# One program instead of three: attention, expert stage and last stage without a meeting of all engines between them

## The chip, the cores and the metric

The kernel runs on one core of one Trainium2 chip. That core has five engines with a queue of their own: PE (TensorE, matrix products), DVE (VectorE), ACT (ScalarE), POOL (GpSimd) and SP (SyncE, which here only issues DMAs). They order themselves by semaphores. The metric is the device time of the whole kernel in microseconds; lower is better.

## What is computed

```python
h = tok(x, channel_weights)          # 16x16 patches summed, 12 channels -> 192: (64 images, 196 tokens, 192)
h = h + attn(layernorm(h))           # 12 heads, softmax kernel features: exp(q.P - |q|^2/2 - max)
h = h + ffn(layernorm(h))            # 8 experts, the 2 best of each token

def ffn(x):                          # gate_scores = x @ Wg; top 2, softmax over the two
    hid = gelu(x @ W1[e] + b1[e])    # 192 -> 384
    y = hid @ W2[e] + b2[e]          # 384 -> 192
    return sum of the two y, weighted by the two probabilities
```

All in float32, with 64 x 196 = 12,544 tokens.

## The kernel before

The kernel is written with semaphores by hand, in three blocks (`nc.Block()`), each with a program for every engine. At the end of a block every engine drains (it waits until its own work is finished) and then all meet; none starts the next block before.

**Block 1, attention.** SP streams the images in; DVE and ACT pool them. Then a loop over the 64 images (`image(b, s)` in each engine's program) computes attention, and `project` on PE and `rows` on ACT leave the result of each image in `h2`. DVE takes the layer norm statistics (`statistics`). For groups of 16 token columns DVE also chooses the experts (`gate`) and builds tables (`table`) which say at which row of a DRAM buffer `slots_d` each tile of 512 tokens of one expert begins. POOL writes the tokens there, one indirect DMA for each of the two experts and each token column (`scatter`, L477). `SENT` = 105 of the 128 columns are sent in block 1, the other 23 during the expert stage. The first 28 tiles (`EARLY`) use columns 0 to 95 only.

**Block 2, expert stage.** 57 tiles: 48 of 512 tokens and 9 of 256. For each, SP reads the table (`place`, two value loads) and loads tokens (`load_x`, L1628), W1 (`load_w1`) and b1, W2, b2 (`load_w2`), with two buffers of each. DVE normalises the tokens (`centred`, L1829), PE transposes them (`turn`, L1692 and L1694), ACT and DVE split them and W1 into a high and a low part (`highs` L1777, `weight_high` L1787, `turned` L1839, `weight_low` L1855), PE forms the hidden layer with five matmuls for each of three parts (`hidden`, L1710 to L1714), ACT takes Gelu (`tile`, L1766), PE forms the output (`output`, L1723), DVE adds b2 (`results`), ACT weights (`weighted`, L1758), POOL writes the rows to `y_d` by indirect DMA (`send`, L1929). Before its first `send`, POOL clears part of `xtr` (L1916) and the buffer `fill` (L1918) and sets four columns in it (L600).

**Block 3, last stage.** 32 groups: SP loads both results of 4 token columns (L1963), DVE adds them and `h2` (L1980, L1985), ACT sends the sum out.

The buffers of the stages share memory: `xin`, `b1t`, `b2t`, `hid`, `ys` of the expert stage and `yin`, `yo` of the last stage lie in `work`, over the attention buffers `ek`, `sq`, `eqt`, `at`; `w1t`, `w2t` and `fill` lie in `us32`, over the channel rows of images 0 to 60. PSUM banks are shared too.

The order on each engine is the order in which the code is written; nothing is scheduled by a planner.

Of the kernel before, what the change touches and what calls it, by code (L numbers as in the profile page):

```python
# [19 lines left out]
ALU = mybir.AluOpType  # L20
ACT = mybir.ActivationFunctionType
AX = mybir.AxisListType
F32 = mybir.dt.float32
# [11 lines left out]
D = 192  # L35
# [68 lines left out]
def vit_block(nc, x, cw, w_qkv, w_proj, b_proj, proj, wg, w1, b1, w2, b2, out):  # L104
    with ExitStack() as ctx:
# [539 lines left out]

        with nc.Block() as block:

            @block.sync
            def _(sp):
# [38 lines left out]
                for s in range(PSL):  # L688
                    sp.wait_ge(pad_out[s], 16 * SPARE // PSL)

            @block.gpsimd
            def _(pool):
# [148 lines left out]
                pool.wait_ge(tables, 7)  # L841
                for b in range(GB - 2, B):
# [19 lines left out]
                    for n in rows[1:]:  # L862
                        if n % GT == 0:
                            pool.wait_ge(gate_d, GSTEPS * (n // GT + 1))
                        scatter(pool, n)

# [206 lines left out]

            @block.vector
            def _(dve):

# [224 lines left out]

            @block.tensor
            def _(pe):

# [311 lines left out]

        with nc.Block() as block:

            @block.sync
            def _(sp):  # L1620
                def place(n):

                    return (sp.value_load(where[0:1, bass.ds(n, 1)], min_val=0, max_val=XROWS - ST),
                            sp.value_load(where[0:1, bass.ds(n + TILES, 1)], min_val=0, max_val=NE - 1))

                def load_x(row, s, nq=SQ):

                    sp.dma_start(xin[:, s, 0:nq, :], slots_d[bass.ds(row, 128 * nq), :].rearrange("(p q) n -> p q n", q=nq))\  # L1628
                      .then_inc(x_ld[s], 16)

                def load_w1(e, s):
                    rows = w1[bass.ds(e, 1)].rearrange("a k n -> (a k) n")
                    sp.dma_start(w1t[:, s, 0:HID], rows[0:128, :]).then_inc(w1_ld[s], 16)
                    for half in range(2):
                        sp.dma_start(w1t[DB * half:DB * half + DB, s, HID:2 * HID], rows[128:D, :]).then_inc(w1_ld[s], 16)

                def load_w2(e, s):
                    sp.dma_start(b1t[:, s, :], b1[bass.ds(e, 1)].rearrange("a (m p) -> (a p) m", p=128),
                                 allow_slow_non_contiguous=True).then_inc(w2_ld[s], 16)
                    sp.dma_start(w2t[:, s, :, :], w2[bass.ds(e, 1)].rearrange("a (m p) n -> (a p) m n", p=128))\  # L1640
                      .then_inc(w2_ld[s], 16)
                    sp.dma_start(b2t[:, s, :], b2[bass.ds(e, 1)].to_broadcast([128, D]))\
                      .then_inc(w2_ld[s], 16)
# [6 lines left out]
                def tiles(first, last):  # L1650
                    with sp.Fori(first // 2, last // 2) as i:
                        for s in range(2):
                            row, e = place(2 * i + s)

                            sp.wait_ge(ypr_done, 4 * i + 2 * s - 2)
                            sp.sem_inc(begun, 1)
                            load_x(row, s)
                            sp.wait_ge(w1_lo, 4 * i + 2 * s - 2)
                            sp.sem_inc(begun, 1)
                            load_w1(e, s)  # L1660

                            sp.wait_ge(ys_b, 2 * i + s - 1)
                            sp.sem_inc(begun, 1)
                            load_w2(e, s)

                tiles(2, EARLY)
                sp.wait_ge(tab_d, TABLED[1])
                for s in range(XSL):
                    sp.wait_ge(hb_out[s], 32 * (NT // XSL))
                for s in range(FSL):  # L1670
                    sp.wait_ge(fill_out[s], 16 * NE // FSL)
                tiles(EARLY, ETILES)
                sp.wait_ge(tab_d, TABLED[2])
                for n in range(ETILES, TILES):
                    row, e = place(n)
                    sp.wait_ge(ypr_done, 2 * n - 2)
                    load_x(row, n % 2, blocks(n))
                    sp.wait_ge(w1_lo, 2 * n - 2)
                    load_w1(e, n % 2)
                    sp.wait_ge(ys_b, n - 1)  # L1680
                    load_w2(e, n % 2)

            @block.tensor
            def _(pe):
# [67 lines left out]
            @block.scalar  # L1752
            def _(act):
                def weighted(n, s):

                    act.wait_ge(ys_b, n + 1)
                    for q in range(blocks(n)):
                        act.activation(ys[:, s, q, :], ys[:, s, q, :], ACT.Copy, scale=ypr[:, s, q, 1:2])\  # L1758
                           .then_inc(ys_done, 1)

                def tile(n, i, s, first=False):
                    act.wait_ge(w2_ld[s], 48 * i + 48)
                    w = 128 * blocks(n)
                    for m in range(3):
                        act.wait_ge(hid_ps, 3 * n + m + 1)
                        act.activation(hid[:, m, 0:w], (p_qk, p_m, p_qd[:, 0, :])[m][:, 0:w], ACT.Gelu,  # L1766
                                       bias=b1t[:, s, m:m + 1]).then_inc(hid_done, 1)
                        if m == 0 and not first:
                            weighted(n - 1, 1 - s)

                def highs(n, first=False):

                    act.wait_ge(xt_ps, n + 1)
                    if not first:
                        act.wait_ge(hid_ps, 3 * n)
                    w = 128 * blocks(n)
                    act.copy(xtr[:, 0, 0, 0:w], p_kd[:, 0, 0:w]).then_inc(xt_hi, 1)  # L1777
                    act.copy(xtr[0:DB, 0, 1, 0:w], p_kd[0:DB, 1, 0:w]).then_inc(xt_hi, 1)
                    act.wait_ge(xt_hi, 3 * n + 2)
                    act.copy(xtr[DB:2 * DB, 0, 1, 0:w], xtr[0:DB, 0, 1, 0:w].bitcast(F32)).then_inc(xt_hi, 1)  # L1780

                def weight_high(n, i, s, first=False):

                    act.wait_ge(w1_ld[s], 48 * i + 48)
                    if not first:
                        act.wait_ge(hid_ps, 3 * n)
                    act.copy(w1r[:, 0, :], w1t[:, s, :]).then_inc(w1_hi, 1)  # L1787

                weight_high(0, 0, 0, first=True)
                highs(0, first=True)  # L1790
                tile(0, 0, 0, first=True)
# [239 lines left out]
```

## Time and profile before

| | us |
|---|---|
| median of 3 runs | 1595.42 |
| lowest and highest | 1593.99, 1595.9 |
| the profiled execution, device time | 1596.2 |
| its span (first to last instruction) | 1594.4 |
| last matmul of attention ends | 993.4 |
| first load of the expert stage | 1005.0 |
| last DMA of the expert stage is issued | 1495.3 |
| first load of the last stage | 1507.1 |

The profile is one execution. Its views used here: the busy time of each engine in a stretch, the instructions in order of time, the rows of one line with their durations, and the waits. PE, DVE, ACT and POOL stand for the engine, and a q behind the name (POOLq, SPq) for its sequencer, which waits, branches and issues DMAs. A time in square brackets behind an instruction is how long its engine sat idle before it, and what ended that. Over the whole span PE is busy 71%, DVE 71%, ACT 50% and POOL 40%.

### The profile page before, as it was taken

To read this page: it belongs to the slowest core of one execution; us is meant where nothing else is said; L and a number is where in the kernel's file an instruction comes from. 1 tells how busy PE (TensorE), PEld (TensorE's weight loads), DVE (VectorE), ACT (ScalarE), POOL (GpSimd) and SP (SyncE) were. 2 spreads that over 40 slices of the span, in tenths; PEclk is the share of its full clock that TensorE was granted. 3 is DMA by queue.
4 is the path that set the end of the run, shared out by engine and by line. 5 is a ranking of instruction groups with operands and counts; after the bars stand their busy time and mean duration, and the time that the engine had idled before them with its cause. 6 is when DMAs were issued, how large, how long until landed. Compare 5 with 4: busy or idle time off the path is not lost. (4 is left out here: it accounts for less than half of the span.)

```text
span 1594.4 us, 27588 instructions
## 1 busy us (share of the span) xinstructions
PE 1134.7 (71%) x7812; PEld 926.7 (58%) x7812; DVE 1138.5 (71%) x2559; ACT 795.1 (50%) x2218; POOL 639.6 (40%) x677
## 2 busy tenths in 40 slices
PE   0303234254779999999999998599999999998300
PEld 0203123042458777878778776488888888887300
DVE  5685988989657878788787886377665655655276
ACT  1423323233136666666666665366666666665200
POOL 6000000000013257777777777265676544443100
PEclk9999999999999999999999999799999999999755
DMA  9999999998000111111111111466777665666398
GB/s 378 426 425 375 406 398 424 368 421 302 4 1 2 53 59 39 42 39 39 41 37 42 39 39 49 119 194 194 235 224 218 190 191 180 189 176 191 109 352 328
DMA packets 145346, 300.50 MB, mean 188 GB/s; under 512 B 53377, under 2 KB 112723, under 8 KB 134515
## 3 DMA queue, kind: packets, MB, share of 16 engines
q1 hardware_dynamic: 101404, 243.82, 42.8%
q0 software_dynamic: 22608, 41.29, 7.8%
q10 hardware_dynamic: 21255, 14.48, 2.9%
q8 instruction: 33, 0.54, 0.1%
q14 instruction: 46, 0.38, 0.1%
HBM read 241.65 MB, written 57.50 MB: 188 GB/s over the span
## 5 line engine op out<-in xcount | busy, mean ns | idle before, releaser
L1083 DVE TENSOR_REDUCE h<-h 128x14 f32<-128x3584 f32 x63 | 244.5, 3881 | 74.6 <-DMA h<-in_x_dram 74.6
L1929 POOL DMA_INDIRECT y_d<-work x210 | 205.0, 976 | 224.5 <-ACT work L1758 175.9
L477 POOL DMA_INDIRECT slots_d<-h,work x256 | 251.8, 984 | 68.2 <-issue 63.1
L887 ACT ACTIVATE h<-h 128x256 f32<-128x256 f32 x294 | 117.5, 400 | 230.0 <-DMA h<-in_x_dram 132.4
L1723 PE MATMUL p_qt<-us,work 128*128 128x192 f32 x1260 | 218.3, 329 | 15.9 <-issue 15.8
L1723 PEld LDWEIGHTS p_qt<-us,work 128*128 128x128 f32 x1260 | 203.2, 190 | 29.4 <-issue 29.4
L819 POOL TENSOR_TENSOR work<-work 98x528 f32<-98x528 f32 x128 | 136.3, 1065 | 144.9 <-ACT work L989 87.4
L1839 DVE TENSOR_TENSOR xtr<-p_kd,xtr 128x512 fp32r<-128x512 f32 (+1 forms) x114 | 68.2, 640 | 116.3 <-ACT xtr L1777 116.0
L1535 PE MATMUL p_qt<-kuw,work 128*98 128x104 f32 x1536 | 149.6, 255 | 1.2 <-ACT work L999 1.2
L1535 PEld LDWEIGHTS p_qt<-kuw,work 128*98 128x98 f32 x1536 | 147.5, 167 | 2.8 <-ACT kuw L972 1.3
L1766 ACT ACTIVATE work<-p_qk,work 128x512 f32<-128x512 f32 (+1 forms) x57 | 37.5, 657 | 156.0 <-PE p_qk L1714 153.6
L999 ACT ACTIVATE work<-p_qt 88x392 f32<-88x392 f32 x192 | 90.5, 487 | 11.0 <-PE p_qt L1502 10.5
L984 ACT ACTIVATE work<-p_kd,kmx 98x528 f32<-98x528 f32 x128 | 89.5, 700 | 0.0
L1222 DVE TENSOR_REDUCE qm<-p_qd 98x12 f32<-98x528 f32 x128 | 89.3, 698 | 0.2 <-PE p_qd L1484 0.2
L1217 DVE TENSOR_REDUCE ss<-work 98x24 f32<-98x384 f32 x128 | 70.5, 550 | 24.1 <-ACT work L980 23.3
L786 POOL COPY work<-work 98x384 bf16<-98x384 bf16 (+1 forms) x5 | 3.7, 736 | 206.6 <-DVE work L1169 206.6
L1414 PE MATMUL p_qd<-w,us 128*112 128x264 bf16 x112 | 38.2, 444 | 66.2 <-DVE h L1183 66.2
L1019 ACT CAST us<-p_qd 36x196 f32 (+1 forms) x64 | 20.1, 314 | 121.3 <-PE p_qd L1555 121.3
L1758 ACT ACTIVATE work<-work 128x192 f32<-128x192 f32 x210 | 78.3, 445 | 3.0 <-DVE work L1869 3.0
L1829 DVE TENSOR_SCALAR work<-work 128x192 f32<-128x192 f32 x210 | 67.3, 382 | 16.9 <-DMA work<-slots_d 16.9
L638 POOL DMA_DIRECT2D work<-pooled_d x4 | 2.7, 674 | 185.0 <-DMA pooled_d<-h 142.8
L1370 PE MATMUL p_qk<-h,work 12*98 12x12 f32 x192 | 33.9, 316 | 59.3 <-DMA work<-pooled_d 59.3
(287 smaller groups left out, 2843.4 us busy)
## 6 DMA issues: line engine op xcount, KB each, us to landing
h<-in_x_dram SPq DMA_DIRECT2D x84, 1792.0 KB, 13.1
work<-slots_d SPq DMA_DIRECT2D x48, 400.0 KB, 3.7
work<-y_d SPq DMA_DIRECT2D x64, 294.0 KB
us<-in_L_ffn_W_dram SPq DMA_DIRECT2D x57, 288.0 KB
us<-in_L_ffn_W_dram SPq DMA_DIRECT2D x57, 192.0 KB
us<-in_L_ffn_W_dram SPq DMA_DIRECT2D x114, 96.0 KB
out_dram<-work ACTq DMA_DIRECT2D x32, 294.0 KB
work<-in_L_ffn_b_dram SPq DMA_DIRECT2D x57, 96.0 KB
```

Of the source, the lines that this page charges most:

```text
L477: pool.indirect_dma_start(out=slots_d[:, :], out_offset=bass.IndirectOffsetOnAxis(ap=hbi[:, k, n:n + 1], axis=0), in_=h2v[:, n, :], in_off ...
L819: pool.tensor_tensor(e, e, d.unsqueeze(3).to_broadcast([HT, 2, NH // 2, M]), ALU.mult)\
L887: op = act.activation(part[:, j], part[:, j], ACT.Copy, accum_out=strips[:, r % RING, 3, j:j + 1])
L984: act.activation(ek[:, s, t, :, 0:HALF], p_kd[0:HT, :, 0:HALF], ACT.Exp, bias=kmx[0:HT, 2:3]).then_inc(ek_done, 1)
L999: act.activation(eqt[0:PM, s, 2 * r:2 * r + 2, :], p_qt[0:PM, r % 2, 0:2 * TOK].rearrange("p (a t) -> p a t", a=2), ACT.Exp).then_inc(eq_d ...
L1083: dve.tensor_reduce(strips[:, r % RING, s, :], xt[:, s, :].rearrange("p (k j l) -> p j k l", k=PATCH, l=PATCH), AX.XY, ALU.add).then_inc(p ...
L1217: dve.tensor_reduce(ss[:, s, t, :], sq[:, t, :].rearrange("p (h d) -> p h d", d=HD), AX.X, ALU.add)\
L1222: dve.tensor_reduce(qm[:, s, t, :].rearrange("p (g h) -> p g h", g=2), p_qd[0:HT, :, 0:HALF].rearrange("p g (h m) -> p g h m", m=M), AX.X, ...
L1535: mm = pe.matmul(p_qt[0:HT, 1, col:col + WIN], eqt[:, s, p, HT * t:HT * t + HT], kuw[:, s, at0:at0 + WIN], start=(p == 0), stop=(p == PAIR ...
L1723: mm = pe.matmul(p_qt[:, q // 2, D * (q % 2):D * (q % 2) + D], hid[:, m, 128 * q:128 * q + 128], w2t[:, s, m, :], start=(m == 0), stop=(m ...
L1758: act.activation(ys[:, s, q, :], ys[:, s, q, :], ACT.Copy, scale=ypr[:, s, q, 1:2])\
L1929: pool.indirect_dma_start(out=y_d[:, :], out_offset=bass.IndirectOffsetOnAxis(ap=ydst[:, s, q:q + 1], axis=0), in_=ys[:, s, q, :], in_offs ...
```

## The change

The two inner block ends go. What followed them on each engine now follows directly in the same program. No instruction of DVE or ACT changes; their code is moved as it is. What orders the stages now:

```diff
 # SP, at the end of the attention program
+                sp.wait_ge(tab_d, TABLED[0])
+                sp.wait_ge(g_ps, B - 2)
+                firsts = [place(s) for s in range(2)]
+                for s in range(2):
+                    load_w1(firsts[s][1], s)
+                for s in range(XSL):
+                    sp.wait_ge(hb_out[s], 32 * (GT * (NG - 2) // XSL))
+                sp.wait_ge(att_ps, B)
+                for s in range(2):
+                    load_x(firsts[s][0], s)
+                for s in range(2):
+                    load_w2(firsts[s][1], s)
-        with nc.Block() as block:
...
-                for s in range(2):
-                    row, e = place(s)
-                    load_x(row, s)
-                    load_w1(e, s)
-                    load_w2(e, s)
 # SP, behind the last tile
-        with nc.Block() as block:
...
+                for n in range(TILES, TILES + 2):
+                    sp.wait_ge(ys_out[n % 2], landed(n, n // 2))
                 for s in range(YSL):
                     load(s, s)
 # POOL, ahead of image GB - 2 = 6
                 pool.memset(pad[:, :, :, :], 0.0).then_inc(tables, 1)
                 pool.wait_ge(tables, 7)
+                pool.memset(xtr[DB:2 * DB, 1, 1, :].bitcast(F32), 0.0).then_inc(xt_blank, 1)
+                pool.wait_ge(xt_blank, 1)
 # POOL, behind the last scatter of attention
-                pool.memset(xtr[DB:2 * DB, 1, 1, :].bitcast(F32), 0.0).then_inc(xt_blank, 1)
-                pool.wait_ge(xt_blank, 1)
+                pool.wait_ge(g_ps, B - 2)
                 pool.memset(fill[:, :, :, :], 0.0).then_inc(tables, 1)
 # PE, ahead of the first hidden layer
                     if first:
                         pe.wait_ge(xt_blank, 1)
+                        pe.wait_ge(h2_done, B)
```

`g_ps` counts images whose `project` is finished, `att_ps` images whose attention matmuls are finished, `hb_out` the scatters that have landed, `ys_out` the rows of `y_d` that have landed, `h2_done` the images copied to `h2` by ACT. `B` is 64.

SP between attention and the expert stage, before. The first two rows are the end of the loop that loads channel rows (`ats`); a TENSOR_LOAD is a value load of the table, an ISA a register instruction.

```order
L684 COMPARE_AND_BRANCH
L646 UNCONDITIONAL_BRANCH [waits pad_out1,pad_out0]
L1619 UNCONDITIONAL_BRANCH [waits barrier_Pool_Activation_PE_DVE_SP_release]
L1623 TENSOR_LOAD where
L1623 ISA x2
L1624 TENSOR_LOAD where
L1624 ISA x2
L1628 ISA
L1628 DMA work<-slots_d 128x800
L1633 ISA
L1633 DMA us32<-in_L0_ffn_W1_dram 128x384
```

And now:

```order
L687 COMPARE_AND_BRANCH
L696 TENSOR_LOAD where [waits tab_d,g_ps,pad_out1,pad_out0]
...
L697 TENSOR_LOAD where
...
L706 DMA us32<-in_L0_ffn_W1_dram 128x384
L708 ISA
L708 DMA us32<-in_L0_ffn_W1_dram 64x384 x2
...
L701 ISA [waits hb_out3,hb_out2,att_ps,hb_out1,hb_out0]
L701 DMA work<-slots_d 128x800
L701 ISA
```

The wait for the barrier is gone; both tiles' table entries are read and both tiles' W1 loaded first, under a wait for image 62, and the tokens (L701) come behind a wait for the last attention matmul.

POOL at the same place, before: the last scatters of attention, then the block end.

```order
L477 DMA slots_d<-h2,work 108544x200 [waits hb_out0]
L477 DMA slots_d<-h2,work 108544x200
L646 UNCONDITIONAL_BRANCH
L1914 UNCONDITIONAL_BRANCH [waits barrier_Pool_Activation_PE_DVE_SP_gather]
L1916 MEMSET xtr 64x512
L1918 MEMSET us32 128x3200 [waits xt_blank]
L600 CAST us32<-work 128x4 [waits tables]
```

And now:

```order
L477 DMA slots_d<-h2,work 108544x200 [waits hb_out0]
L477 DMA slots_d<-h2,work 108544x200
L957 MEMSET us32 128x3200 [waits g_ps]
L600 CAST us32<-work 128x4 [waits tables]
L600 CAST us32<-work 128x4 [waits fill_set] x3
```

The clearing of `fill` follows the last scatter directly, and the clearing of `xtr` has gone to image 6.

## Rows read from the trace of the kernel before

**Rows 1.** Stretches: span, busy of PE, PEld, DVE, ACT, POOL, clock, DMA share, GB/s

```profile
1030.00:1080.00 50.00, 48.42 (x277) 43.42 (x276) 37.13 (x114) 32.17 (x63) 34.22 (x35) 1.00 0.70 207
...
1515.00:1594.00 79.00, 0.00 (x0) 0.00 (x0) 58.46 (x61) 0.00 (x0) 0.00 (x0) 0.50 0.89 342
```

**Rows 2.** First block end, line 646: duration ns min/median/max, first and last start

```profile
L646 POOLq DRAIN  x1: 15871/15871/15871, 986.9 to 986.9; - x1
```

**Rows 3.** In order of time: start us, us, instruction, [idle before <-releaser]; end of attention

```profile
980.15 0.30 SPq L667 DMA_DIRECT2D ats<-pooled_d  x1
...
987.34 2.30 PE L1535 MATMUL p_qt<-kuw,work 128*98 128x104 f32 x24
...
993.38 0.49 ACT L1013 COPY h<-p_m 98x400 f32<-98x400 f32 x1 [1.71 <-PE p_m L1547]
993.91 0.62 DVE L1249 BATCH_NORM_STATS2 bn<-h 98x6 f32<-98x192 f32 x2 [3.42 <-ACT h L1013]
994.58 0.95 POOL L477 DMA_INDIRECT slots_d<-h,work  x1 [0.30 <-issue]
```

**Rows 4.** The same view, first tile of the expert stage

```profile
1003.62 2.77 POOL L1918 MEMSET us<- 128x3200 f32 x1
1005.04 0.36 SPq L1628 DMA_DIRECT2D work<-slots_d  x1
...
1007.92 1.25 DVE L1829 TENSOR_SCALAR work<-work 128x192 f32<-128x192 f32 x4 [13.39 <-DMA work<-slots_d]
...
1008.69 0.35 SPq L1642 DMA_DIRECT2D work<-in_L_ffn_b_dram  x1
...
1009.22 1.11 PE L1692 MATMUL p_kd<-ident,work 128*128 128x128 f32 x4 [15.88 <-DVE work L1829]
...
1010.21 0.56 DVE L1855 TENSOR_TENSOR w1r<-us,w1r 128x384 fp32r<-128x384 f32 x1 [1.05 <-ACT w1r L1787]
...
1013.32 0.96 DVE L1829 TENSOR_SCALAR work<-work 128x192 f32<-128x192 f32 x3 [1.96 <-DMA work<-slots_d]
...
1014.48 1.27 DVE L1839 TENSOR_TENSOR xtr<-p_kd,xtr 128x512 fp32r<-128x512 f32 x2
...
1016.00 0.77 PE L1710 MATMUL p_qk<-xtr,w1r 128*128 128x512 f32 x1 [4.81 <-DVE xtr L1839]
...
1018.85 1.28 ACT L1766 ACT_TABLE_LOAD   x1 [5.92 <-PE p_qk L1714]
...
1023.13 0.59 ACT L1777 CAST xtr<-p_kd 128x512 fp32r<-128x512 f32 x1 [0.18 <-PE p_kd L1694]
```

**Rows 5.** The same view, second tile

```profile
1026.93 0.53 PE L1710 MATMUL p_qk<-xtr,w1r 128*128 128x512 f32 x1
...
1028.49 0.69 ACT L1766 ACTIVATE work<-p_qk,work 128x512 f32<-128x512 f32 x1 [2.79 <-PE p_qk L1714]
```

**Rows 6.** Stretches of half a microsecond, columns as in group 1

```profile
997.50:998.00 0.50, 0.00 (x0) 0.00 (x0) 0.00 (x0) 0.00 (x0) 0.00 (x0) 0.60 0.00 0
...
1466.00:1466.50 0.50, 0.17 (x2) 0.00 (x0) 0.19 (x1) 0.50 (x3) 0.00 (x0) 1.00 0.46 164
...
1468.50:1469.00 0.50, 0.50 (x4) 0.50 (x4) 0.47 (x5) 0.00 (x0) 0.00 (x0) 0.64 0.83 206
```

**Rows 7.** Token loads, line 1628: time from issue to landing

```profile
DMA to landing us min/median/max: 2.5/3.7/4.7
```

**Rows 8.** In order of time, end of the expert stage and first load behind it

```profile
1495.26 0.96 POOL L1929 DMA_INDIRECT y_d<-work  x1 [0.30 <-issue]
1507.11 21.69 SPq L1963 DMA_DIRECT2D work<-y_d  x22
```

**Rows 9.** Second block end, line 1617, columns as in group 2

```profile
L1617 POOLq DRAIN  x1: 9045/9045/9045, 1497.8 to 1497.8; - x1
```

**Rows 10.** Between the landing of the last rows and the meeting, columns as in group 1

```profile
1497.50:1507.00 9.50, 0.00 (x0) 0.00 (x0) 0.00 (x0) 0.00 (x0) 0.00 (x0) 0.50 0.00 0
```

More of the change, by code:

```diff
@@ new lines, in tiles @@
+                def tiles(first, last):
+                    with sp.Fori(first // 2, last // 2) as i:
+                        for s in range(2):
+                            row, e = place(2 * i + s)
+                            sp.wait_ge(ypr_done, 4 * i + 2 * s - 2)
+                            sp.sem_inc(begun, 1)
+                            load_x(row, s)
+                            sp.wait_ge(w1_lo, 4 * i + 2 * s - 2)
+                            sp.sem_inc(begun, 1)
+                            load_w1(e, s)
+                            sp.wait_ge(ys_b, 2 * i + s - 1)
+                            sp.sem_inc(begun, 1)
+                            load_w2(e, s)
@@ new lines, in _ @@
+                tiles(2, EARLY)
+                sp.wait_ge(tab_d, TABLED[1])
+                for s in range(XSL):
+                    sp.wait_ge(hb_out[s], 32 * (NT // XSL))
+                for s in range(FSL):
+                    sp.wait_ge(fill_out[s], 16 * NE // FSL)
+                tiles(EARLY, ETILES)
+                sp.wait_ge(tab_d, TABLED[2])
+                for n in range(ETILES, TILES):
+                    row, e = place(n)
+                    sp.wait_ge(ypr_done, 2 * n - 2)
+                    load_x(row, n % 2, blocks(n))
+                    sp.wait_ge(w1_lo, 2 * n - 2)
+                    load_w1(e, n % 2)
+                    sp.wait_ge(ys_b, n - 1)
+                    load_w2(e, n % 2)
@@ L691, in _ @@
+                with sp.Fori(1, NT // GG // YSL) as i:
+                    for s in range(YSL):
+                        sp.wait_ge(sum1, YSL * i + s - YSL + 1)
+                        load(YSL * i + s, s)
             @block.gpsimd
@@ new lines, in weight_high, with step @@
+                def weight_high(n, i, s, first=False):
+                    act.wait_ge(w1_ld[s], 48 * i + 48)
+                    if not first:
+                        act.wait_ge(hid_ps, 3 * n)
+                    act.copy(w1r[:, 0, :], w1t[:, s, :]).then_inc(w1_hi, 1)
+                weight_high(0, 0, 0, first=True)
+                highs(0, first=True)
+                tile(0, 0, 0, first=True)
+                highs(1)
+                weight_high(1, 0, 1)
+                def step(n, i, s):
+                    tile(n - 1, i + s - 1, 1 - s)
+                    highs(n)
+                    weight_high(n, i, s)
@@ L1302, in _ @@
+                for s in range(YSL):
+                    group(0, s, first=True)
+                with dve.Fori(1, NT // GG // YSL) as i:
+                    for s in range(YSL):
+                        group(i, s)
             @block.tensor
```

476 lines of the change are left out of this document (204 added, 272 removed).

## The prediction

> **What bounds the kernel now.** I read first how busy the engines are in each stretch, then the two places at which all engines meet. In the expert stage PE is busy 48.42 of 50 us at a granted clock of 1.00; in the last stage the DMA engines have a share of 0.89 and move 342 GB/s [rows 1]. The change adds nothing to either stage and takes nothing from it. Between the stages there is a time in which no engine works, and that is where the change acts.
>
> The rows of the first block end show who is late. POOL's last scatter ends at 994.58 + 0.95 = 995.53 [rows 3], but its DRAIN ends at 986.9 + 15.87 = 1002.8, and no engine can go on before that [rows 2]. So POOL drains for 7.3 us after its last instruction, while PE's last matmul ended before ACT's copy at 993.38, and DVE was done at 993.91 + 0.62 = 994.53 [rows 3]. Only then does SP read the table and load: tokens at 1005.04; DVE starts on them at 1007.92, PE at 1009.22 [rows 4]. The second end has the same shape. The last indirect DMA ends at 1496.22 [rows 8]; POOL waits there until all rows have landed; that wait is over by 1497.8, where its drain of 9.05 us begins [rows 9]. In the stretch 1497.50 to 1507.00 no engine works and the DMA share is 0.00 [rows 10]. The first load of the last stage is issued at 1507.11 [rows 8].
>
> **Part 1: the second meeting goes.** SP now waits for the landing itself (ys_out) and issues its eight loads. POOL passed the same wait between 1497.5, when traffic had ended [rows 10], and 1497.8 [rows 9]; I take 1497.7. The loads read only rows that have landed, and nothing else is awaited. From 1507.11 the gain is 9.4 us. DVE and ACT have been idle for long by then. POOL still drains at the end of the program, beside the last stage of 87.3 us, which covers 9 us. The pace of the last stage is that of its DMAs [rows 1], which don't change, so the gain stays: **9.4 us**. The bounds are 9.6 (SP goes at 1497.5) and 9.0 (it needs 0.3 us more).
>
> **Part 2: the first meeting goes.** I follow the first tile.
> SP passes g_ps >= 62 where it passed it for its last channel rows, at 980.15 [rows 3]. From POOL's drain at 1002.8 [rows 2] to the first load at 1005.04 [rows 4] two value loads took at most 2.2 us; four take at most 4.4. The seven loads of tile 0 are issued from 1005.04 to 1009.04 [rows 4], 0.57 us each, so six W1 loads take 3.4. SP is free at 988.3, and att_ps = 64 comes at 987.34 + 2.30 = 989.64 [rows 3]: SP waits, so the tokens are asked for at 989.8, and 990.3 for tile 1. They land 2.5 to 4.7 us later [rows 7], by 994.5 and 995.0. The scatters they need (columns 0 to 95) were issued before image 61. W1 has been there for long, and W2 is needed only by the output.
> DVE ends its statistics at 994.53 and takes `centred` of tile 0 at once: 994.55, against 1007.92 before. All later steps, with the durations of [rows 4]: `centred` 1.25, to 995.80; PE transposes from 995.85 (two fours of at most 1.11 at the lower clock, to 997.9); meanwhile `weight_low`, two of 0.56, on DVE to 996.98 (ACT can make the high part right behind its copy, which ends at 993.87 [rows 3]); `centred` of tile 1 1.25 to 998.25, where before DVE idled 1.96 us for its tokens [rows 4]; `turned` 1.27 to 999.5; first hidden matmul at 999.7. ACT's three high parts, 0.59 each [rows 4], follow the transposes and end at 999.7 at the latest, so this side path is as long. Before it was 1016.00 [rows 4]: **16.3 us** earlier. It is more than the 13.4 of DVE's start because tile 1's tokens no longer come late, and because W1's high part no longer waits for its load.
>
> **What follows the first tile.** Each later step waits on a tile number: loads on ypr_done, w1_lo and ys_b, the gate, the table and the 23 late scatters stand between fixed tiles. So the rest moves as one piece. POOL: its last scatter, then 2.77 us for `fill` [rows 4] and four small casts, are over by 999.5; its first `send` is needed near 1014. The memset of `xtr`, moved to image 6, is 0.5 us on an engine with more than half of the attention stage free, and I cost it at nothing (bound 0.5). PE's new wait for h2_done is met at 993.87.
>
> **The clock.** Before, the grant was still 1.00 after the last matmul and fell, from 2.4 to 1.2 GHz, in the stretch 997.50 to 998.00 [rows 6]; the first hidden layer, from 1016.00, began at the lower level. Will the shorter pause save that? In the changed kernel PE stands still from 993.4 to 995.85, works 1 to 2 us, and stands still again to 999.7. Late in the expert stage a pause of only 2.2 us (PE stops in the stretch 1466.00 to 1466.50) was followed by a fall at 1468.5 to 1469.0, under full work [rows 6]. That is the nearest row, so I take the first hidden layer at the lower clock as before. Then the path from its start to the next `highs` is as before, 1023.13 - 1016.00 = 7.13 us [rows 4]. If the clock stayed up, ACT's first Gelu would come 1.56 us after the start [rows 5], plus the table load of 1.28 [rows 4], plus three Gelus of 0.6 to 0.7: 4.75 instead of 7.13. Bounds of this term: 0 and +2.4; I take 0.
>
> **The sum.** 9.4 + 16.3 = 25.7 us. The profiled execution has 1594.4 of span and 1.8 around it; 1596.2 - 25.7 = 1570.5. It lay 0.8 above the median of the runs (1595.42), so the median becomes **1569.7**.
>
> **Where the memset may collide.** `fill` is now cleared at 995.6 to 998.4, just when DVE works on the first tile; before, DVE was idle then [rows 4]. No row of before shows a DVE instruction held up by a memset of POOL. If DVE's `centred` of tile 1 had to wait for it, it would start at 998.4 instead of 997.0: the path is 1.4 us longer. If the memset got in ahead of the fourth instruction of `centred` of tile 0 (it starts at 995.49, the memset at 995.55), PE would start 2.8 us later. The Trainium skill, SBUF — State Buffer, section Who interferes with whom, says this would happen: a `tensor_scalar` that runs in the mode with two ports shares them with GpSimd, and whoever comes second waits for the whole instruction. By the page the sum would be 24.3 instead of 25.7. The trace is open on it.
>
> **The rivals.**
> 1. *The memset holds DVE* (above): 25.7 - 1.4 = 24.3, time 1571.1; at worst 22.9, time 1572.5. For it: both instructions work on SBUF at the same moment, and no row excludes it. Against: no row shows it, `centred` is no quicker than an instruction with two operands (1.25 us for 4 x 192 columns, 0.56 for 384 [rows 4]), and POOL may be busy with its scatters until 1002.8, as the drain suggests; then the memset falls into a time when DVE waits for PE.
> 2. *The clock stays up*: 25.7 + 2.4 = 28.1, time 1567.3; with rival 1 1568.7.
> 3. *The meeting was not what the engines waited for*: POOL's 7.3 us before the first meeting might be work which the tokens need. Then tile 0 starts as late as before, only 9.4 us are won, time 1586.0. Against: tiles 0 and 1 need columns 0 to 95 alone, and rows of later ones were issued one after another without a pause.
> 4. *Slower*: the clock stays low deep into the expert stage. PE is the bound there: 48.42 of 50 us for 277 matmuls, which at 8 + 15 + 24 = 47 for each tile is 8.5 us a tile [rows 1]. At half the clock a tile takes up to 17. After 25.7 / 8.5 = 3 tiles the gain is gone, and five tiles at the lower clock give 1612. That needs a clock which doesn't return in 51 us of dense work; before, it was back at 1.00 by 1030, 14 us after the first hidden matmul [rows 1, 4]. The place would be tiles 0 to 4.
>
> **How the numbers follow.** Forecast 0.42, rival 1 0.30, rival 2 0.18, rival 3 and partly lost gains between 1576 and 1592 0.06, rival 4 0.02, others with more gain 0.02. 0.2% (3.2 us) is about what a measurement of this kernel can tell from no change. All but rival 4 lie beyond it on the fast side: faster 0.97, same 0.01, slower 0.02. The range takes in 1567.3 and 1572.5, with the spread of the runs (1.9 us) and the bounds of the small terms (0.4 and 0.5) on either side: 1564.5 to 1576.
>
> **What the profile after would show.** `centred` of tile 0 starts at 994.6, right behind the statistics; the tokens have landed by 994.5; the first hidden matmul is at 999.7 (rival 1: 1001 to 1002.5, with `centred` of tile 1 starting when the memset ends); the next `highs` 7.1 us behind it (rival 2: 4.8); the first load of the last stage within 0.3 us of the landing, at 16.3 + 9.4 us before 1507.1, so 1481.4; from there 87.3 us to the end. I am wrong if SP reaches its token loads after 990, if the tiles of the expert stage have another pace than before, or if the first group of the last stage waits longer for its loads.

## The result and the profile after

| | before | after |
|---|---|---|
| median, us | 1594.7 (4 runs, 1593.66 to 1595.9) | 1572.58 (4 runs, 1571.82 to 1573.1) |
| ratio | | 0.9861, 95% interval 0.9844 to 0.9878 |
| span of the profiled execution | 1594.4 | 1571.3 |

The change wins 22.1 us by the medians, where 25.7 was forecast. The time lies in the range, 2.9 us above the point, where rival 1 put its worst case (1572.5).

The first fence is the changed kernel at the seam between attention and the expert stage, in order of time (start us, us, instruction, idle time before it and its releaser). It answers to [rows 3, 4].

```profile
987.87 0.86 SPq L701 DMA_DIRECT2D work<-slots_d  x2
...
991.76 0.83 ACT L1233 CAST w1r<-us 128x768 fp32r<-128x768 f32 x1
...
991.89 0.62 DVE L1453 BATCH_NORM_STATS2 bn<-h 98x6 f32<-98x192 f32 x2 [3.42 <-ACT h L1139]
992.43 4.48 DVE L1509 TENSOR_SCALAR work<-work 128x192 f32<-128x192 f32 x4
992.57 1.16 POOL L477 DMA_INDIRECT slots_d<-h,work  x1 [0.30 <-issue]
993.73 2.77 POOL L957 MEMSET us<- 128x3200 f32 x1
...
996.96 1.11 PE L1932 MATMUL p_kd<-ident,work 128*128 128x128 f32 x4 [5.63 <-DVE work L1509]
...
998.00 1.25 DVE L1509 TENSOR_SCALAR work<-work 128x192 f32<-128x192 f32 x4
...
1001.19 0.76 PE L1951 MATMUL p_qk<-xtr,w1r 128*128 128x512 f32 x1 [2.26 <-DVE xtr L1519]
...
1003.74 1.28 ACT L1212 ACT_TABLE_LOAD   x1 [3.07 <-PE p_qk L1955]
...
1007.86 0.59 ACT L1223 CAST xtr<-p_kd 128x512 fp32r<-128x512 f32 x1 [0.18 <-PE p_kd L1934]
```

Look at the fourth row. `centred` (four instructions, L1509) follows the statistics at once, so the meeting is gone. But the four take 4.48 us where they took 1.25 before [rows 4] and take 1.25 again for tile 1 at 998.00. The memset of `fill` lies inside, from 993.73 to 996.50. A narrower look at DVE finds the one instruction of the four that was held, the third, of some 0.37 us by itself:

```profile
993.00 3.63 DVE L1509 TENSOR_SCALAR work<-work 128x192 f32<-128x192 f32 x1
```

It ends at 996.63, just behind the memset. PE, which waits for `centred`, shows the same in its bracket: 5.63 us idle.

The second fence is the seam before the last stage, with POOL's drain at the end of its program (duration ns min/median/max, start). It answers to [rows 8, 9].

```profile
1480.20 0.96 POOL L968 DMA_INDIRECT y_d<-work  x1 [0.30 <-issue]
1482.61 19.44 SPq L765 DMA_DIRECT2D work<-y_d  x19
```

```profile
L649 POOLq DRAIN  x1: 9045/9045/9045, 1482.8 to 1482.8; - x1
```

The first load now comes 2.41 us after the start of the last indirect DMA; before it was 11.85 [rows 8]. The drain still takes 9045 ns, as in [rows 9], but lies beside the last stage.

The third is stretches of the changed kernel (span, busy of PE, PEld, DVE, ACT, POOL, clock, DMA share, GB/s), to be held against [rows 1, 6], and the token loads' time to landing, against [rows 7].

```profile
994.00:995.00 1.00, 0.00 (x0) 0.00 (x0) 1.00 (x1) 0.00 (x0) 1.00 (x1) 1.00 1.01 319
995.00:996.00 1.00, 0.00 (x0) 0.00 (x0) 1.00 (x1) 0.00 (x0) 1.00 (x1) 0.71 0.78 233
...
1005.00:1055.00 50.00, 48.68 (x272) 43.48 (x272) 33.99 (x103) 32.68 (x63) 27.46 (x28) 0.99 0.60 172
1491.60:1571.00 79.40, 0.00 (x0) 0.00 (x0) 57.81 (x61) 0.00 (x0) 0.00 (x0) 0.50 0.88 337
```

```profile
DMA to landing us min/median/max: 2.5/3.6/4.9
```

PE fills the expert stage as before and the DMAs fill the last stage as before. The clock still fell from 2.4 to 1.2 GHz before the first hidden layer, at about 995.5.

To compare kernels I cut each profiled execution at four rows: the end of DVE's last statistics (S), the start of ACT's first `highs` of tile 1 (A is the time up to it), the start of POOL's last indirect DMA (B), the first load of the last stage (C), and the end (D). All in us:

| kernel | S | A | B | C | D | span |
|---|---|---|---|---|---|---|
| before | 994.53 | 28.60 | 472.13 | 11.85 | 87.29 | 1594.4 |
| after | 992.51 | 15.35 | 472.34 | 2.41 | 88.69 | 1571.3 |
| difference | -2.02 | -13.25 | +0.21 | -9.44 | +1.40 | -23.1 |

A and C are the change. S is not: over all 14 kernels profiled here it lies between 990.11 and 996.16, the first meeting there or not (991.77 in a kernel that has it). Of the 2.02 us between the two kernels of the table, 1.76 lie within the first of the 64 images (9.77 us from its first attend matmul to that of the next image, 8.01 in after), where nothing was changed. Nor is D the change: it is 89.32 in a kernel with the second meeting and 87.11 in one without. So one profile tells a total to some 6 us only, and A to 0.8 us (it lies between 11.53 and 12.35 in the four kernels that share the seam of experiment 1, experiment 6 among them). The time from S to the first hidden matmul is 4.92 to 4.94 us in the same four. The experiments are read by pieces first and by medians second.

### The profile page after: what moved, and what is told of

Its sections match the earlier page's. It is cut to its first block, busy times and chain, and to the rows that moved or that the text cites. A ratio compares the mean times of both kernels' runs of the same rounds, so it can differ in the third digit from the quotient of the medians.

```text
span 1571.3 us, 27569 instructions
## 1 busy us (share of the span) xinstructions
PE 1130.5 (72%) x7812; PEld 922.9 (59%) x7812; DVE 1142.6 (73%) x2559; ACT 795.1 (51%) x2218; POOL 640.8 (41%) x677
## 4 chain that ended last, share of the span: by engine, by line
PE 53%; DVE 19%; DMA 18%; issue 5%; ACT 3%; SPq 1%; POOL 0%; ACTq 0%; DVEq 0%; POOLq 0%
DMA h<-in_x_dram 13%; PE p_qt L1964 13%; PE p_qt L1844 6%; DVE h L1287 6%; DMA work<-y_d 4%; PE p_m L1854 3%; PE p_m L1822 3%; PE p_m L1856 3%; PE p_qk L1832 2%; PE p_qt L1811 2%; DVE work L369 2%; PE p_qd L1793 2%; DVE h L1387 2%; PE p_kd L1932 1%; PE p_kd L1934 1%
## 5 line engine op out<-in xcount | busy, mean ns | idle before, releaser
L1125 ACT ACTIVATE work<-p_qt 88x392 f32<-88x392 f32 x192 | 90.5, 487 | 10.6 <-PE p_qt L1811 9.9
L1426 DVE TENSOR_REDUCE qm<-p_qd 98x12 f32<-98x528 f32 x128 | 89.3, 698 | 0.2 <-PE p_qd L1793 0.2
L1509 DVE TENSOR_SCALAR work<-work 128x192 f32<-128x192 f32 x210 | 70.8, 398 | 3.8 <-DMA work<-slots_d 3.8
```

The source lines that it names most:

```text
L1125: act.activation(eqt[0:PM, s, 2 * r:2 * r + 2, :], p_qt[0:PM, r % 2, 0:2 * TOK].rearrange("p (a t) -> p a t", a=2), ACT.Exp).then_inc(eq_d ...
L1426: dve.tensor_reduce(qm[:, s, t, :].rearrange("p (g h) -> p g h", g=2), p_qd[0:HT, :, 0:HALF].rearrange("p g (h m) -> p g h m", m=M), AX.X, ...
L1509: dve.tensor_scalar(xin[:, s, q, 0:D], xin[:, s, q, 0:D], xin[:, s, q, W_MEAN:W_MEAN + 1], xin[:, s, q, W_MEAN + 1:W_MEAN + 2], ALU.subtra ...
```

## The experiments

Each was run beside the kernel before on the same chip. "Late fill" is the changed kernel with the first edit below; several others build on it.

**1. The memset of fill waits until DVE is through with the first two tiles' `centred`.**

```diff
                 pool.wait_ge(g_ps, B - 2)
+                pool.wait_ge(xn_done, 2 * SQ)
                 pool.memset(fill[:, :, :, :], 0.0).then_inc(tables, 1)
```

> The changed kernel with one more wait: POOL clears fill only after DVE has done centred of tiles 0 and 1 (xn_done >= 8). In the changed kernel the four centred instructions of tile 0 took 4.48 us instead of 1.25, and POOL's memset of 2.77 us ran in that time. Theory (the memset holds DVE up): the four take 1.25 to 1.3 us again, the first hidden matmul comes 5.2 us after the end of the statistics instead of 8.7, and the time falls by 3.2 to 3.5 us, to about 1569.2. Rival (DVE is held by POOL's last scatters, or its tokens arrive piece by piece): centred stays at 4 us or more and the time stays within 1 us of 1572.6.

Measured: 1569.22 us (5 runs), ratio 0.9838, 0.9821 to 0.9854. The same view as above, of this kernel:

```profile
993.02 0.62 DVE L1454 BATCH_NORM_STATS2 bn<-h 98x6 f32<-98x192 f32 x2 [3.42 <-ACT h L1140]
993.56 1.23 DVE L1510 TENSOR_SCALAR work<-work 128x192 f32<-128x192 f32 x4
...
997.25 2.77 POOL L958 MEMSET us<- 128x3200 f32 x1 [2.34 <-DVE work L1510]
...
998.57 0.77 PE L1952 MATMUL p_qk<-xtr,w1r 128*128 128x512 f32 x1 [2.63 <-DVE xtr L1520]
```

With the memset away, `centred` takes 1.23 us and the first hidden matmul comes 4.93 us after the statistics' end, not 8.68. A falls from 15.35 to 11.69. The memset now lies beside `turned`, which has one operand in PSUM and is not held (1.27 us). So the memset's place cost 3.7 us of A, and the sum without it was right: 28.60 - 11.69 = 16.9, where 16.3 was forecast. Against the changed kernel itself the medians say little, 0.9838 and 0.9861 with intervals that overlap; the comparison on one chip is with experiment 2.

**2. The same memset in eight pieces.**

```diff
-                pool.memset(fill[:, :, :, :], 0.0).then_inc(tables, 1)
+                for n in range(FSL):
+                    for h in range(2):
+                        op = pool.memset(fill[:, n, 2 * h:2 * h + 2, :], 0.0)
+                op.then_inc(tables, 1)
```

> The changed kernel with the memset of fill cut into 8 pieces of 400 columns (0.35 us each) at the same place. Theory with a lock held for one whole instruction: DVE gets in between two pieces, so the four centred instructions lose at most about 0.35 us each, 1.25 becomes 1.6 to 2.7, and the time is 1.8 to 3 us below the changed kernel. Rival (POOL has precedence as long as it has work, or shares the port by rate): centred still takes about 4.5 us, time as the changed kernel.

Measured: 1572.99 us (4 runs), ratio 0.9865, 0.985 to 0.988; on the same chip as experiment 1, so 3.8 us above it.

```profile
992.19 4.75 DVE L1512 TENSOR_SCALAR work<-work 128x192 f32<-128x192 f32 x4
...
993.49 3.05 POOL L959 MEMSET us<- 128x400 f32 x8
```

DVE didn't get in between the pieces: it was held through all eight. Pieces back to back are no cure; a memset at another time is (experiments 1 and 6).

**3 and 4. One meeting put back.** Experiment 3 is the changed kernel with the last stage in a block of its own (SP's waits on `ys_out` back on POOL); experiment 4 is the kernel before with only its second block end removed.

```diff
 # 3, on SP behind the last tile
-                for n in range(TILES, TILES + 2):
-                    sp.wait_ge(ys_out[n % 2], landed(n, n // 2))
...
+        with nc.Block() as block:
 # 4, on SP behind the last tile
+                for n in range(TILES, TILES + 2):
+                    sp.wait_ge(ys_out[n % 2], landed(n, n // 2))
...
-        with nc.Block() as block:
```

> The changed kernel with the second meeting put back, the first still gone. Theory (each meeting costs POOL's drain, and the parts add up): first load of the last stage 11.8 us after the start of the last indirect DMA instead of 2.4, time about 1572.6 + 9.4 = 1582.0, last stage 87.3 or 88.7 us. If the last stage takes 87.3 us with the meeting and 88.7 without, 1.4 us of the second part were given back there; then the time is 1580.6. Rival (the first meeting's removal is worth nothing by itself): 1595.

> The kernel before with the second meeting alone removed. Theory: 1594.7 - 9.4 = 1585.3, or 1586.7 if the last stage is 1.4 us longer without the meeting; the first hidden matmul 21.5 us after the end of the statistics as before. Rival (the last stage is bound by DMAs that start late after any pause): less than 5 us gained.

Measured: experiment 3 1583.08 us (0.992, 0.9905 to 0.9935), experiment 4 1584.86 us (0.9936, 0.9921 to 0.9951). The rows of experiment 3's second seam and its drain:

```profile
1481.02 0.96 POOL L954 DMA_INDIRECT y_d<-work  x1 [0.30 <-issue]
1492.88 1.24 SPq L1959 DMA_DIRECT2D work<-y_d  x3
```

```profile
L649 POOLq DRAIN  x1: 9045/9045/9045, 1483.6 to 1483.6; - x1
```

and POOL's drain in experiment 4, with what waited for it:

```profile
L646 POOLq DRAIN  x1: 15889/15889/15889, 984.2 to 984.2; - x1
```

```profile
1000.29 0.52 POOL L1961 MEMSET xtr<- 64x512 f32 x1 [7.51 <-POOLq L646]
...
1005.57 1.25 DVE L1856 TENSOR_SCALAR work<-work 128x192 f32<-128x192 f32 x4 [13.79 <-DMA work<-slots_d]
```

C is 11.86 with the second meeting and 2.41 without, whatever the first seam does; A is 28.91 with the first meeting in experiment 4, where C is 2.41, and 16.03 without it in experiment 3. The two are independent and add up: by the medians removing the first meeting is worth 11.9 us (experiment 3 against before on its chip, 1594.94), the second 10.1; both together were 22.1 in the main comparison.

**5 and 6. POOL done earlier.** Two more token columns are left for the expert stage, so that POOL's last scatter of attention starts at 988.00, not 994.58. Experiment 5 is the kernel before with it, experiment 6 the changed one.

```diff
-LATE = 3
+LATE = 1
```

> The kernel before with two of the scattered columns (4 of POOL's 12 back-to-back scatters at the end) moved from attention to the expert stage, so that POOL's last scatter ends 5.0 us earlier, at about 990.5, ahead of the other engines' end. Theory (the drain is a time after POOL's last scatter): the meeting ends 5 us earlier, 997.8 instead of 1002.8, time 1594.7 - 5.0 = 1589.7. Rival (the drain is paid from the moment at which all engines are done, or waits for something else): 1594.7, unchanged within 1 us. The two columns are sent in tiles 7 and 8 and later; that costs nothing if POOL's slack there holds.

> The changed kernel with the same two columns moved: POOL's last scatter ends 5.0 us earlier, so the memset of fill is over before DVE starts centred, without any new wait. Theory (the memset holds DVE): as with the late memset, centred of tile 0 takes 1.25 us, time about 1569.2. Rival (something else in POOL's tail holds DVE): 1572.6.

Measured: experiment 5 1606.81 us (1.0081, 1.0064 to 1.0098), experiment 6 1586.08 us (0.9951, 0.9932 to 0.9969). First seam of experiment 5:

```profile
L646 POOLq DRAIN  x1: 13964/13964/13964, 981.9 to 981.9; - x1
```

```profile
996.13 0.52 POOL L1916 MEMSET xtr<- 64x512 f32 x1 [7.18 <-POOLq L646]
```

The drain ends at 995.9, 6.9 us after the last scatter's end at 988.96; in the kernel before it was 7.3. The other engines were done at 991.97. So the drain follows POOL's last indirect DMA, not the other engines, and the seam was shorter by 3.75 us (A 24.85). In experiment 6 the memset came at 990.06, when DVE had nothing to do, and `centred` took 1.23 us: the same as in experiment 1 by another way. Yet both kernels got slower than what they started from, by some 12 to 14 us, where 5.0 and 3.4 less had been forecast. What SP waited for in 30 us around tile 28 (us in total, times, longest), in experiment 6:

```profile
SPq L751 <- DMA slots_d<-h,work: 17.6, 1, 17.6
```

The same line of the kernel before and of the changed one:

```profile
SPq L1671 <- DMA slots_d<-h,work: 0.6, 1, 0.6
```

```profile
SPq L751 <- DMA slots_d<-h,work: 3.2, 1, 3.2
```

Tile 28 is the first that may use all columns, so SP waits there for every scatter. Two more columns make the last scatter two tiles later, and 17.6 us of wait appear. In the changed kernel this wait is 3.2 us instead of 0.6: the step from tile 27 to tile 28 (from one high part of W1 to the next) takes 10.28 us, where the steps beside it take 8.67 and where the same step took 8.66 in the kernel before, so 1.6 us are lost here that the prediction didn't see. What made the scatters late is below, in 9 to 12.

**7. The clock kept up.** Experiment 1 with 18 matmuls into a PSUM bank whose content is not used, around the transposes of tile 0; they compute nothing of the result.

```diff
+                def filler(n):
+                    for k in range(n):
+                        pe.matmul(p_m[:, :], onesb[:, :], w72[:, 0:512], start=True, stop=True)
+                pe.wait_ge(h2_done, B)
+                filler(8)
 # turn of tile 0
+                filler(10)
```

> The changed kernel with the late memset, and 8 + 10 matmuls of 512 columns without any use on PE, ahead of and behind the first transposes, so that PE has no pause. It asks what the clock costs there. Theory: the granted clock stays at 1.00, the five matmuls of a third take 1.13 us instead of 2.27, the next highs come 4.8 us after the first hidden matmul instead of 7.1 (6.7 in the changed kernel), and the time is about 2 us below the kernel with the late memset alone, 1567.3. Rival (the path there is ACT's: table load and Gelus): no more than 0.5 us.

Measured: 1569.54 us (5 runs), ratio 0.9844, 0.983 to 0.9858. Stretches, and ACT from the first table load on:

```profile
993.50:999.00 5.50, 5.03 (x26) 2.50 (x27) 5.43 (x15) 2.33 (x4) 2.86 (x3) 1.00 0.74 204
999.00:1003.60 4.60, 4.54 (x23) 3.62 (x23) 1.89 (x4) 3.10 (x5) 2.27 (x5) 1.00 0.31 79
```

```profile
1000.49 1.28 ACT L1213 ACT_TABLE_LOAD   x1 [2.37 <-PE p_qk L1956]
...
1003.59 0.58 ACT L1224 CAST xtr<-p_kd 128x512 fp32r<-128x512 f32 x1
```

The clock stays at 1.00 (2.4 GHz) and the way from the first hidden matmul (999.01) to the next `highs` is 4.58 us, where rival 2 said 4.75; without the filler it is 6.76. A falls by 2.2 to 9.51. But the median is that of experiment 1, where 2 us less were forecast, so the seam's gain was given back later. In the profile B rises from 470.85 to 477.20. That is more than the medians bear out, because the profiled execution (1573.46) is the slowest of the five. Of the 6.35 us, 3.2 lie in tiles 27 to 29, where SP waits 3.5 us for the scatters (2.9 in experiment 1) and PE's clock is at 1.2 GHz from 1242.5 to 1245.9; 2.8 lie in the last ten tiles.

**8. The loads not ahead.** Experiment 1 with SP's loads of tiles 0 and 1 all behind its wait for the last attention matmul.

```diff
-                firsts = [place(s) for s in range(2)]
-                for s in range(2):
-                    load_w1(firsts[s][1], s)
...
+                    row, e = place(s)
+                    load_x(row, s)
+                    load_w1(e, s)
+                    load_w2(e, s)
```

> The changed kernel with the late memset, and with SP's order of before: table entries, tokens, W1 and W2 of tile 0, then of tile 1, all behind att_ps. It asks what the loads ahead are worth. Expected: the tokens of tile 0 are asked for 2.2 us later than 987.9, land about 993, W1 of tile 0 about 994, tokens of tile 1 are asked for 5.3 us later still and land about 998.5; centred of tile 1 starts 3 us later than with the loads ahead. Time 2 to 4 us above the kernel with the late memset. Rival (the first loads are hidden anyway): equal within 0.5 us.

Measured: 1573.73 us (4 runs), ratio 0.9871, 0.9849 to 0.9892. DVE at the seam:

```profile
996.67 1.25 DVE L1508 TENSOR_SCALAR work<-work 128x192 f32<-128x192 f32 x4 [1.61 <-DMA work<-slots_d]
...
1002.09 1.25 DVE L1508 TENSOR_SCALAR work<-work 128x192 f32<-128x192 f32 x4 [2.06 <-DMA work<-slots_d]
```

DVE waits for tokens at both tiles and A is 16.02 instead of 11.69. The order of the loads (table entries and W1 of both tiles ahead, then the tokens of both) is worth 4.3 us of A, and 4.8 up to the first hidden matmul (9.73 instead of 4.93 behind S); which of the loads counts most was not tested apart. On the same chip it is 4.2 us against experiment 7, which has the filler too.

**9 to 12. What gives the gain back.** Experiment 10 is experiment 1 with the last 16 columns scattered one tile earlier, experiment 9 is experiment 7 with the same. Experiments 11 and 12 are 10 and 9 with 15 more waits on POOL that are all met already.

```diff
 # 9 and 10
-                    elif whole + 2 <= n < whole + 2 + GT:
+                    elif whole + 1 <= n < whole + 1 + GT:
...
-                        scatter(pool, SENT + n - 2)
+                        scatter(pool, SENT + n - 1)
 # 11 and 12, behind the memset of fill
+                for _ in range(15):
+                    pool.wait_ge(tables, 8)
```

> The late fill of the earlier experiment, and the last 16 token rows are each scattered one tile earlier (with the sends of tiles 8 to 23 instead of 9 to 24). The gate of the last group is done at 1077.5 in the changed kernel's trace and tile 8's sends end at 1090.9, so POOL doesn't wait for it. Theory A: tile 28's token loads wait for the last scatters, which POOL's pause of 2 us (346th indirect DMA) makes late; without that wait the cast of W1's high part of tile 28 comes 8.7 us after that of tile 27 (9.36 in the late-fill kernel). Gain 0.6 to 1 us: about 1568.5, and the pause of 2.0 us stays where it is counted in instructions. Theory B: the stretched tile has nothing to do with the scatters: 9.4 us as before, and the time is the same as with the late fill, 1569.2.

> The late fill, the useless matmuls of the earlier experiment that keep the clock up, and the last 16 token rows scattered one tile earlier. Theory A: the 2.2 us which the kept clock had won at the first tile were given back at tiles 28 and 29 (11.27 and 9.91 us instead of 8.7 each), because their loads wait for the last scatters, the slower the more the tiles ahead of them are early. With the scatters early both tiles take 8.7 us again; from the start of the first hidden layer's successor to the last indirect DMA it takes 471 us as in the late-fill kernel, not 477. Time about 1565 to 1567. Theory B: the useless matmuls themselves cost what was given back, or the wait is for something else: 1569.5 as before, tiles 28 and 29 long again.

> The kernel with the late fill and the early scatters, with 15 more waits on POOL behind the fill memset, all on a value that is reached already: no work, but POOL's program is 15 instructions longer from there on. In the kernel without them POOL's last indirect DMA started 2.33 us behind the one before it, with nothing to wait for (0.30 everywhere else). Theory A: this pause belongs to a place in POOL's program (its code is fetched there). Then it moves away from the last DMA, which follows at 0.30 us; the last stage's first load is 2.0 us earlier against the stage's start, and the time falls from 1569.6 to about 1567.6. Theory B: the pause belongs to the data or to the number of DMAs (the 466th): it stays at the last DMA with 2.33 us, and the time stays at 1569.6.

> The same 15 waits in the kernel with the late fill, the kept clock and the early scatters, where the last indirect DMA was late by 2.34 us too. Theory A (a place in POOL's program): the pause goes from there and the time falls from 1570.6 to about 1568.6, less if the clock of the last small tiles stays up. Theory B (data or count): no change, 1570.6. That the kept clock still gives nothing at the end would say that its 2.2 us are given back in the small tiles, where PE's clock fell twice (0.66 and 0.68 in stretches of 5 us) in the profile without the waits and not at all in that of the changed kernel.

Measured: experiment 10 1569.62 (0.9852, 0.9833 to 0.9872), 9 1570.59 (0.9859, 0.9839 to 0.9879), 11 1572.28 (0.9854, 0.9839 to 0.9869), 12 1572.03 (0.9851, 0.9837 to 0.9864); before stood at 1593.19 on the chip of 9 and 10 and at 1595.12 on that of 11 and 12. By ratio all four are level with experiments 1 and 7 within their intervals, so none of the gains that were forecast for 9, 10, 11 and 12 came.

The part on the scatters was right. SP's wait for them is gone, and three tiles from 27 on take 26.00 us in experiment 10 (26.68 in 1) and 26.04 in experiment 9 (29.86 in 7). But the gain went at the other end of the stage. Where POOL waits for nothing, its indirect DMAs follow each other 0.30 us apart. The records show few longer pauses. Two don't matter here: 1.57 us ahead of the 128th DMA in all kernels, inside attention, and 4.2 us ahead of the 247th in the changed kernel and in experiments 1 to 3 and 7 to 12, which POOL makes up within two tiles. The one that matters comes late. In the changed kernel it is here, just ahead of the last scatters:

```profile
1216.66 0.97 POOL L968 DMA_INDIRECT y_d<-work  x1 [1.34 <-ACT work L1204]
1219.64 0.96 POOL L968 DMA_INDIRECT y_d<-work  x1 [2.01 <-issue]
```

In the kernel before it stood three tiles earlier (18 DMAs), where POOL caught up before the last scatter; that is why tile 28 is late only after the change. In experiments 9 to 12 it isn't there but at the very last DMA, with nothing to hide it. Experiment 10:

```profile
1472.06 0.96 POOL L969 DMA_INDIRECT y_d<-work  x1 [2.29 <-ACT work L1205]
1475.36 0.96 POOL L969 DMA_INDIRECT y_d<-work  x1 [2.33 <-issue]
```

Two us are lost there, more than tile 28 gave. I took it for a place in POOL's program. Experiment 11 speaks against that: with 15 more instructions it is still at the last DMA,

```profile
1480.95 0.95 POOL L971 DMA_INDIRECT y_d<-work  x1 [2.33 <-issue]
```

and in experiment 12 too. In the changed kernel no packet of the DMA queues for instructions falls into the pause either; the nearest is 10 us ahead of it. What makes the pause, and why the order of the scatters moves it, stays open.

The pause and POOL's drain go together. With the early scatters the drain behind the expert stage, with all rows landed as before, is no longer 9045 ns. Experiment 10:

```profile
L649 POOLq DRAIN  x1: 225/225/225, 1477.9 to 1477.9; - x1
```

It is 225 ns in experiments 9 to 12, all four, and 9045 or 9372 ns in the other ten kernels. So the 9 us that the second meeting costs in the kernel before are not a fixed price of a meeting: they hang on something that the order of the scatters changes. In experiments 9 to 12 a meeting there might have cost little more than the pause; no run tries it, and the cause is as open as that of the pause.

The second taker is PE's clock in the nine small tiles. Stretches of experiment 12 and, behind it, of experiment 1:

```profile
1468.00:1474.00 6.00, 5.39 (x19) 4.84 (x18) 0.00 (x0) 1.57 (x5) 1.93 (x2) 0.50 0.10 33
```

```profile
1468.00:1474.00 6.00, 4.05 (x27) 3.58 (x26) 1.50 (x7) 2.25 (x6) 1.92 (x2) 1.00 0.11 36
```

In the small tiles PE is not the bound and pauses; in the profiles of before and of experiments 3, 5, 6, 7, 9, 10 and 12 its clock fell to 1.2 GHz there once or twice, in those of after and of experiments 1, 2, 4, 8 and 11 it didn't. From tile 47 to tile 56 before took 57.9 us, after 56.9, experiment 9, with two falls, 59.1. All three kernels with the filler have such a fall. Experiment 9 is experiment 10 with the filler: A is 2.05 us less and B 2.55 more, and 2.2 of these lie behind tile 47. In the same way experiment 12 has 2.84 less and 3.83 more than 11. So in these profiles what the filler wins at the first tile is paid back where the clock falls at the end. Why it falls in one kernel and not in another is open: one profile of each can't tell the kernel from the run.

No version beats experiment 1 by more than its interval. It is 0.2% under the changed kernel, 1569.2 against 1572.6, from different chips and with overlapping intervals; on one chip there is the comparison with experiment 2, whose `centred` is held as in after.

## Why the prediction was right, and where it was off

**The second meeting** (forecast 9.4). Measured: C fell by 9.44 in after and in experiment 4, and it is 11.86 again in experiment 3. The reading of [rows 8 to 10] held within 0.1 us, and the drain beside the last stage costs nothing: D is 88.69 here, within the 87.1 to 89.3 of kernels with and without.

**The first meeting** (forecast 16.3). The steps up to DVE held. SP asked for the tokens at 987.87, DVE began at 992.43, right behind the statistics, and W1's high part was made at 991.76, right behind ACT's copy of the last image. Then the term *the memset may collide* failed. I took it at 0 and gave rival 1, the hold, 0.30; it was what happened, at 3.2 us on `centred` (4.48 for 1.25), a little more than the worst case of 2.8, and 3.5 us up to the first hidden matmul (8.68 behind the statistics, forecast 5.17). The error in the working was to reason from starts: the memset was recorded as starting 1.2 us behind the statistics, where I had put it, and by that it should have met the fourth instruction at most. It was the third, begun 0.7 us before the memset's recorded start, that didn't finish; in experiment 1 the same four ran beside the same scatter without loss. A span on POOL is rough, so such an overlap has to be priced as a whole hold, or not at all. The argument that the drain showed POOL to be busy until 1002.8, so that the memset would come late, was wrong: in the changed kernel the memset starts at once behind the last scatter, at 993.73. The Trainium skill, SBUF — State Buffer, section Who interferes with whom, had the mechanism: the second to come waits for the whole instruction. Here the trace agrees that the hold lasts until the memset ends (experiments 1 and 6 against after). That the held instruction was the second to come it doesn't show, since the records put its start 0.73 us ahead of the memset's. For eight memsets in a row the runs show more than the rule says: DVE didn't get in between them (4.75 us).

**The clock** (forecast 0). Right: it fell at about 995.5 in the changed kernel, and the way to the next `highs` took 6.67 instead of 7.13. Experiment 7 shows that 2.2 us lay there.

**What follows the first tile** (forecast: moves as one piece). Nearly: B is 472.34 for 472.13. That is the sum of +1.6 at tile 28 (POOL's pause now ahead of the last scatters), -1.0 in the small tiles (no fall of the clock) and -0.4 elsewhere. I had named the 23 late scatters as fixed to tile numbers, but not asked how much later they could come before SP's wait for them (0.6 us in before) holds up a tile.

**The sum.** 9.44 + 13.25 = 22.7 for the two seams in the profile, 22.1 by the medians. The forecast was 25.7; the memset's place took 3.7 of it and the rest of the first seam gave 0.6 more, which makes 22.6. The point forecast was off for this one term. That the time lies within the range is no luck, since the range was drawn to take the hold in, but its worst case was put a little too low. Rivals 3 and 4 did not occur: the tokens landed in time, and the clock was back within tile 0.

## What to carry to other kernels

A meeting of engines costs what its slowest drain costs, and it holds back loads that could run ahead of it. At the first seam the drain ended 8.3 us behind the other engines, and 16.9 us were to be had; the order of the loads alone was worth 4.3 of them (experiment 8). So look for the engine whose drain outlasts its last instruction (here POOL, 7 to 9 us after indirect DMAs in ten of the 14 kernels, 0.2 us in the other four), measure that drain in the trace at hand, and wait at the buffers instead. Whatever ran in the shadow of the meeting then falls on other work: list it, above all POOL's memsets beside DVE, and hang it behind a wait so that it runs where DVE is not on the path. And for each gain ask what later wait has little air left (a table, a late scatter), since the gain is taken back there.

## What the runs showed of the hardware

- POOL's drain behind the expert stage, each time with all rows landed, took 9045 ns in eight kernels here (before, after, experiments 1 to 4, 7 and 8), 9372 ns in experiments 5 and 6, and 225 ns in experiments 9 to 12. Behind the scatters of attention it ended 7.3 us after the last one in before and in experiment 4, 6.9 us in experiment 5.
- DVE's `tensor_scalar` on SBUF was held through a memset of POOL, and through eight memsets back to back (4.48 and 4.75 us instead of 1.25); its `tensor_tensor` with one operand in PSUM was not (1.27 us beside the memset). In experiments 1 and 10 a `tensor_scalar` of 128x4 took 1.80 us beside the memset, 0.21 in after with no memset beside it. POOL in turn took 1.16 us for an indirect DMA beside DVE's `centred`, 0.96 alone.
- One pause of 2.0 to 2.3 us between two indirect DMAs of POOL, at the 328th of 466 in the kernel before, the 346th in the changed one, and the last in experiments 9 to 12. The long drain is there where this pause is ahead of the last DMA, the short one where it is at the last.
- The end of attention came between 990.1 and 996.2 us in 14 kernels whose attention is the same but for a memset. The attend matmuls of the first image (24) took 4.12 us in the profile of before and 2.35 in that of after. From the first of them to the next image's it took 8.00 or 8.01 us in five kernels (after, 4, 5, 9, 10) and 9.4 to 10.6 in the other nine. In the five, the trace's first record of a granted clock (1.00 in all) comes ahead of these matmuls, in the nine behind their start. The 1.00 that the views print for the time before that record is therefore no measurement, and a lower clock fits the longer times. The rest of the spread lies ahead of the first image, which started between 462.2 and 465.7 us.
